# Taking the variance of y straight from the PSUM bank, and sharing the beta row between GpSimd and VectorE

## The chip, the cores and the metric

The program runs on the 8 cores of one Trainium2 chip, one launch, with no traffic between the cores. The metric is device time in microseconds (us) of the slowest core. Every core has a TensorE (matmul), a VectorE, a ScalarE, a GpSimd and a SyncE, which issues the DMAs; SBUF is the working memory, and TensorE writes its results to eight PSUM banks. In the profile's rows the engines are PE, PEld (TensorE's weight loads), DVE (VectorE), ACT (ScalarE), POOL (GpSimd) and SP (SyncE).

## The reference

One transformer block on 2048 tokens of width 512: a scan layer, whose output y (2048 x 2048) is normalised and projected back to width 512, and an MLP behind it. Cut to the part around the change:

```python
def _L0_attn_ref(x, W_in, W_out, gamma, beta, D):
    ...
    y = y * jax.nn.silu(z_t)                      # 2048 tokens x 2048
    mu = y.mean(-1, keepdims=True)
    var = y.var(-1, keepdims=True)
    y = (y - mu) * jax.lax.rsqrt(var + EPS) * gamma + beta
    return y @ W_out.T
...
x = x + ga * _L0_attn_ref(h, ...)                 # gate ga: one value per column
h = _layernorm(x, axis=-1) * (1 + cb) + sb
x = x + gb * _L0_ffn_ref(h, ...)                  # two matmuls with a GELU between
```

## The kernel before

Each core owns 256 tokens, as two row chunks of 128 partitions. All matmuls that matter for accuracy are made of three products of a high and a low part (`w_hi`, `w_lo`, `y_hi`, `y_lo`), so every weight tile is split on the chip: ScalarE casts the high part (`w_hi`, L560), GpSimd or VectorE subtracts it from the raw tile to get the low part (`w_lo`, L479 on GpSimd, L844 on VectorE).

Order is written out by hand, engine by engine: each engine has a program of its own, and semaphores join them. Three stages follow one another. First the 16 pairs of heads (`step(cur, nxt)`), whose y is added up into two PSUM banks as a projection of the y that is not normalised yet. Then a short stage in which that sum becomes the rows of x behind the first layer, and these are normalised: the change lies here. Last the MLP, 16 groups of hidden columns, on TensorE without a break.

The short stage works like this. The mean and the mean of squares of y, per token, stand in PSUM bank 5: 128 partitions, and four columns for each row chunk c, of which column 0 holds the mean and column 2 the mean of squares. TensorE puts them there by small matmuls (L1334) and says so by `ystat_psum`. VectorE copies the eight columns to SBUF (`yst`, L1111), squares the mean (L1114), subtracts it from the mean of squares (L1115, `yvar_ready`); ScalarE takes the root (L748, with EPS as a bias read from the tile `eps_col`); VectorE makes the inverse root (L795 to L798). Then for each chunk it scales the projected rows out of the bank (`t_row`, L1123) and adds the residual rows (`x1`, L1127; the rows call it `x`). Their statistics (L806, L808), a second inverse root and the normalised rows (`xn`, L1142) follow on VectorE, and TensorE transposes `xn` (L1511).

The residual rows `x_beta` are the rows of x, in the tile `xin`, with one row added to all of them: `wb_sum`, the projected beta times the gate. VectorE makes that row in the last step (L1041, `s2_ready`), and GpSimd adds it to both chunks (L519), between the third and the fourth piece of the last weight block that it splits.

TensorE, waiting for `xn`, has filler: 8 small matmuls that sum two modulation rows (L1496, into other columns of bank 5, so they wait until bank 5 has been read), and 17 matmuls whose result nobody reads (`keep_warm`, L1191), which are there to keep it busy.

Of the kernel before, what the change touches and what calls it, by code (L numbers as in the profile page):

```python
# [13 lines left out]
ALU = mybir.AluOpType  # L14
ACT = mybir.ActivationFunctionType
# [14 lines left out]
OC = OWN // P  # L30
# [9 lines left out]
EPS = 1e-5  # L40
# [22 lines left out]
def adaln_block(nc, x, x_earlier, cols, w_blocks, w_out, w_decay, b2, w_mod, out):  # L63
# [3 lines left out]
    with ExitStack() as ctx:  # L67
        def sb(name, shape, dt=F32):
            return ctx.enter_context(nc.sbuf_tensor(name, shape, dt))

        def sem(name):
            return ctx.enter_context(nc.semaphore(name))
# [4 lines left out]
        ps = [ctx.enter_context(nc.psum_tensor(f"bank{i}", [P, 512], F32)) for i in range(8)]  # L77
# [7 lines left out]
        eps_col = sb("eps_col", [P, 1])  # L85
# [38 lines left out]
        wb_sum = sb("wb_sum", [P, E])  # L124
# [18 lines left out]
        yst = sb("yst", [P, OC, 4])  # L143
        yv = sb("yv", [P, 4, OC])
# [20 lines left out]
        x_beta = xin[:, HALO // P:, :]  # L165
# [5 lines left out]
        x_loaded = [sem(f"x_loaded{c}") for c in range(RC)]  # L171
# [40 lines left out]
        out_psum = sem("out_psum")  # L212
        wsums_psum, mrow_psum, mrow_ready, s2_ready, xbeta_ready = \
            (sem(n) for n in ("wsums_psum", "mrow_psum", "mrow_ready", "s2_ready", "xbeta_ready"))
        shifted_psum = sem("shifted_psum")
        ystat_psum, ystat_read, yvar_ready, ystd_ready = \
            sem("ystat_psum"), sem("ystat_read"), sem("yvar_ready"), sem("ystd_ready")
        yrstd_ready = sem("yrstd_ready")
        tables_ready = sem("tables_ready")
        gated, x1_ready, gb2_ready, xout_ready = \  # L220
# [15 lines left out]
        def since(eng, s, value):  # L236

            if value > 0:
                eng.wait_ge(s, value)
# [218 lines left out]
        def _(pool):  # L458
# [13 lines left out]
            def split_low(m, piece):  # L472
                if low_on_vector(m, piece):
                    return
                part = slice(piece * E, (piece + 1) * E)
                raw_here(pool, m, piece)
                high_made(pool, m, piece)
                block_free(pool, m, piece)
                nc.gpsimd.tensor_tensor(w_lo[m % 2][:, part], w_raw[m % 2][:, part],  # L479
                                        w_hi[m % 2][:, part].bitcast(F32), ALU.subtract).then_inc(wlo_pool, 1)  # L480
# [9 lines left out]
            def decayed_c(n):  # L490
                i = n % 2
                pool.wait_ge(cT_ready, n + 1)
                pool.wait_ge(ecum_ready, n + 1)
                since(pool, y_psum, n - 1)
                nc.gpsimd.tensor_tensor(c_dec[i][:], cT[i][:], e_cum[i][:], ALU.mult).then_inc(cdec_ready, 1)  # L495
# [11 lines left out]
            def step(cur, nxt):  # L507
                m = cur + 2
                split_low(m, 0)
                split_low(m, 1)  # L510
                if nxt is not None:
                    decayed_c(nxt)
                split_low(m, 2)
                if nxt is None:

                    pool.wait_ge(s2_ready, 1)
                    for c in range(OC):
                        pool.wait_ge(x_loaded[c + 1], 16)
                        nc.gpsimd.tensor_tensor(x_beta[:, c, :], x_beta[:, c, :], wb_sum[:], ALU.add)\  # L519
                            .then_inc(xbeta_ready, 1)  # L520
                if nxt is not None:

                    i = cur % 2
                    pool.wait_ge(y_ready, cur + 1)
                    pool.wait_ge(zeroed, 7)
                    since(pool, ystats_done, 2 * cur)
                    nc.gpsimd.tensor_tensor(y_sum[:], y_sum[:], y_raw[i][:], ALU.add).then_inc(ystats_done, 1)
                    pool.wait_ge(ysq_ready, cur + 1)
                    nc.gpsimd.tensor_tensor(yy_sum[:], yy_sum[:], y_sq[i][:], ALU.add).then_inc(ystats_done, 1)  # L529
                split_low(m, 3)  # L530
            mixer(step)

            for k in (2, 3):
# [18 lines left out]
        def _(act):  # L552
# [192 lines left out]
            act.wait_ge(y_psum, PAIRS - 1)  # L745
            nc.scalar.copy(minus_means[:], ps[0][:, 0:OWN]).then_inc(mrow_ready, 1)
            act.wait_ge(yvar_ready, 1)
            nc.scalar.activation(yv[:, 1, :], yv[:, 2, :], ACT.Sqrt, bias=eps_col[:]).then_inc(ystd_ready, 1)  # L748

            row_std(1, OC)  # L750
            fetch_table(ACT.Gelu)
# [28 lines left out]
        def _(dve):  # L780
            def chain_on(s):
                count = [0]

                def link(*done):

                    count[0] += len(done)
                    for ins in done:
                        ins.then_inc(s, 1)
                    dve.wait_ge(s, count[0])
                return link  # L790
            link, e_link = chain_on(dve_chain), chain_on(e_chain)
# [315 lines left out]
            step(PAIRS - 1, None)  # L1107


            dve.wait_ge(ystat_psum, 1)  # L1110
            nc.vector.tensor_copy(yst[:], ps[5][:, 0:4 * OC].rearrange("p (c n) -> p c n", c=OC)).then_inc(ystat_read, 1)  # L1111
            dve.wait_ge(ystat_read, 1)
            mean, meansq = yst[:, :, 0], yst[:, :, 2]
            link(nc.vector.tensor_tensor(yv[:, 3, :], mean, mean, ALU.mult))  # L1114
            nc.vector.tensor_tensor(yv[:, 2, :], meansq, yv[:, 3, :], ALU.subtract).then_inc(yvar_ready, 1)  # L1115
            dve.wait_ge(yvar_ready, 1)
            link(nc.vector.tensor_scalar(yv[:, 0, :], yv[:, 2, :], EPS, None, ALU.add))
            dve.wait_ge(ystd_ready, 1)
            inverse_root(link, yv[:, 0, :], yv[:, 1, :], yv[:, 2, :], yv[:, 3, :], (yrstd_ready, 1))
            dve.wait_ge(yrstd_ready, 1)  # L1120
            for c in range(OC):
                dve.wait_ge(shifted_psum, c + 1)
                nc.vector.scalar_tensor_tensor(t_row[:, c, :], ps[6 + c][:], yv[:, 2, c:c + 1], gate_a[:],  # L1123
                                               ALU.mult, ALU.mult).then_inc(gated, 1)
                dve.wait_ge(gated, c + 1)
                dve.wait_ge(xbeta_ready, c + 1)
                nc.vector.tensor_tensor(x1[:, c, :], t_row[:, c, :], x_beta[:, c, :], ALU.add).then_inc(x1_ready, 1)  # L1127

            def mixed_row(c):
# [51 lines left out]
        def _(pe):  # L1181
# [308 lines left out]


            pe.wait_ge(modsum_step, KT * (GB - GA))
            pe.wait_ge(ystat_read, 1)
            for v in (SB, CB):
                for k in range(KT):
                    ins = nc.tensor.matmul(ps[5][:, KT * v + k:KT * v + k + 1], lhsT=mod_sum[v][:, k * P:(k + 1) * P],  # L1496
# [121 lines left out]
```

## Time and profile before

| what | us |
|---|---|
| time before, median of 3 runs (lowest to highest) | 284.66 (283.55 to 284.85) |
| the profiled execution's own time | 282.54 |
| its span on the slowest core, core 2 | 280.8 |
| spans of the eight cores | 276.3 to 280.8 |
| span of the core next to it, core 0 | 279.5 |
| TensorE matmul busy on core 2 | 266.4 (95%) |
| VectorE busy on core 2 | 211.5 (75%) |
| ScalarE busy on core 2 | 150.0 (53%) |
| GpSimd busy on core 2 | 171.0 (61%) |

The profile is of one execution. The median of the three runs lies 2.12 us above that execution's time, and the time lies 1.74 us above the longest span: the span runs from a core's first to its last instruction. A row of the timeline gives the start from the span's begin, the duration and the engine; durations of matmuls overlap, since they are pipelined. A granted clock of 1.00 is TensorE's 2.4 GHz, of 0.50 its 1.2 GHz.

### The profile page before, as it was taken

The numbers are of one execution on the slowest core, as the hardware profiler recorded it, in microseconds if no ns is written. First come the engines' busy times: TensorE is split into PE (matmuls) and PEld (weight loads), VectorE is DVE, ScalarE is ACT, GpSimd is POOL, SyncE is SP. The second block draws the span as 40 slices with busy tenths as digits, with TensorE's granted clock in tenths as the row PEclk, the third lists the DMA queues.
The fourth block names the chain that finished last, engine by engine and source line by source line (L and its number), as shares of the span: only waits on it lengthen the run. The fifth ranks groups of instructions, "written<-read, shape, count | busy, mean of one in ns | idle before, by whom it ended". The sixth has DMA issues, their size and how long they took to land.

```text
span 280.8 us, 6172 instructions; the slowest of 8 cores (276.3 to 280.8 us)
## 1 busy us (share of the span) xinstructions
PE 266.4 (95%) x2068; PEld 235.5 (84%) x2068; DVE 211.5 (75%) x453; ACT 150.0 (53%) x334; POOL 171.0 (61%) x158
## 2 busy tenths in 40 slices
PE   6879999999999999999999999999989799999990
PEld 6456898989989899898998998989967699988980
DVE  5727688878988779798788898877967955685833
ACT  4425655565456565555564654746482347676520
POOL 7017598595785956968759569396598025534230
PEclk9986999999999999999999999999999979999998
DMA  7999438948446976555774654657517302575002
GB/s 151 194 348 292 113 99 196 284 158 210 128 105 166 225 192 178 83 162 179 222 190 112 175 156 86 213 125 137 123 43 139 75 0 77 158 209 155 5 6 81
DMA packets 15253, 41.76 MB, mean 149 GB/s; under 512 B 1840, under 2 KB 6128, under 8 KB 12912
## 3 DMA queue, kind: packets, MB, share of 16 engines
q1 hardware_dynamic: 15216, 41.30, 56.9%
q8 instruction: 19, 0.31, 0.4%
q14 instruction: 18, 0.15, 0.2%
HBM read 40.74 MB, written 0.56 MB: 147 GB/s over the span
## 4 chain that ended last, share of the span: by engine, by line
PE 83%; DVE 8%; DMA 4%; issue 2%; SPq 1%; ACT 1%; DVEq 0%; ACTq 0%
PE bank L1184 17%; PE bank L1186 15%; PE bank L1185 15%; PE bank L1363 4%; DMA w_mod_sb<-w_mod_dram 4%; PE bank L1429 3%; PE bank L1558 3%; PE bank L1436 3%; PE bank L1553 3%; PE bank L1555 3%; PE bank L1430 3%; PE bank L1393 2%; PE bank L1383 2%; PE bank L1376 2%; PE bank L1350 1%
## 5 line engine op out<-in xcount | busy, mean ns | idle before, releaser
L479 POOL TENSOR_TENSOR w_lo<-w_raw,w_hi 128x512 fp32r<-128x512 f32 x84 | 118.5, 1426 | 35.1 <-ACT w_hi L560 33.9
L1184 PE MATMUL bank<-hT_hi,w_hi 128*128 128x256 f32 x312 | 92.6, 297 | 0.0
L1186 PE MATMUL bank<-hT_hi,w_lo 128*128 128x256 f32 x312 | 88.3, 283 | 0.0
L1185 PE MATMUL bank<-hT_lo,w_hi 128*128 128x256 f32 x312 | 88.3, 283 | 0.0
L1184 PEld LDWEIGHTS bank<-hT_hi,w_hi 128*128 128x128 f32 x312 | 59.7, 191 | 5.0 <-issue 2.6
L1185 PEld LDWEIGHTS bank<-hT_lo,w_hi 128*128 128x128 f32 x312 | 59.6, 191 | 0.6
L1186 PEld LDWEIGHTS bank<-hT_hi,w_lo 128*128 128x128 f32 x312 | 59.5, 191 | 0.0
L560 ACT CAST w_hi<-w_raw 128x512 fp32r<-128x512 f32 x96 | 58.3, 618 | 1.6 <-PE bank L1558 1.3
L495 POOL TENSOR_TENSOR c_dec<-cT,e_cum 128x256 f32<-128x256 f32 x16 | 13.8, 862 | 46.1 <-ACT cT L638 44.8
L968 DVE SCALAR_TENSOR_TENSOR wb_sum<-o_raw,col,wb_sum 128x512 f32<-128x512 f32 x16 | 21.9, 1370 | 0.5
L844 DVE TENSOR_TENSOR w_lo<-w_raw,w_hi 128x512 fp32r<-128x512 f32 x12 | 14.5, 1205 | 8.4 <-ACT w_hi L560 8.4
L1184 PE MATMUL bank<-w_hi,hT_hi 128*128 128x256 f32 x64 | 18.3, 285 | 0.0
L1186 PE MATMUL bank<-w_hi,hT_lo 128*128 128x256 f32 x64 | 18.1, 284 | 0.0
L1185 PE MATMUL bank<-w_lo,hT_hi 128*128 128x256 f32 x64 | 18.1, 283 | 0.0
L977 DVE SCALAR_TENSOR_TENSOR dec<-cum_b,cum_s,causal 128x128 f32<-128x128 f32 x60 | 18.0, 357 | 0.0
L625 ACT COPY bT<-bank 128x256 f32<-128x256 f32 x16 | 6.0, 373 | 20.9 <-PE bank L1186 20.9
L964 DVE SCALAR_TENSOR_TENSOR wg_sum<-o_raw,col,wg_sum 128x512 f32<-128x512 f32 x16 | 16.5, 1034 | 0.0
L1191 PE MATMUL bank<-ident,ones 128*128 128x128 f32 x90 | 14.4, 331 | 2.1 <-POOL causal L465 2.1
L1191 PEld LDWEIGHTS bank<-ident,ones 128*128 128x128 f32 x90 | 13.8, 244 | 2.1 <-POOL causal L465 2.1
L1045 DVE TENSOR_TENSOR y_lo<-y_raw,y_hi 128x256 fp32r<-128x256 f32 x16 | 9.5, 594 | 8.0 <-ACT y_hi L704 8.0
L767 ACT ACTIVATE y_raw<-bank,col 128x256 f32<-128x256 f32 x16 | 7.6, 474 | 14.6 <-PE bank L1186 12.2
L529 POOL TENSOR_TENSOR yy_sum<-yy_sum,y_sq 128x256 f32<-128x256 f32 x15 | 15.0, 1002 | 0.0
(198 smaller groups left out, 556.9 us busy)
## 6 DMA issues: line engine op xcount, KB each, us to landing
w_raw<-w_blocks_dram SPq DMA_DIRECT2D x14, 1024.0 KB, 5.9
w_raw<-w_blocks_dram SPq DMA_DIRECT2D x16, 512.0 KB, 5.2
o_raw<-w_out_dram SPq DMA_DIRECT2D x16, 256.0 KB, 5.8
w_mod_sb<-w_mod_dram SPq DMA_DIRECT2D x4, 1024.0 KB, 10.4
cum_b<-cum_rows_scratch SPq DMA_DIRECT2D x30, 128.0 KB, 7.9
w_mod_sb<-w_mod_dram SPq DMA_DIRECT2D x8, 256.0 KB, 9.3
w_raw<-w_blocks_dram SPq DMA_DIRECT2D x8, 256.0 KB, 8.0
xin<-x_dram SPq DMA_DIRECT2D x3, 256.0 KB, 4.5
```

Source lines behind the costliest of these rows:

```text
L479: nc.gpsimd.tensor_tensor(w_lo[m % 2][:, part], w_raw[m % 2][:, part], w_hi[m % 2][:, part].bitcast(F32), ALU.subtract).then_inc(wlo_pool, 1)
L495: nc.gpsimd.tensor_tensor(c_dec[i][:], cT[i][:], e_cum[i][:], ALU.mult).then_inc(cdec_ready, 1)
L529: nc.gpsimd.tensor_tensor(yy_sum[:], yy_sum[:], y_sq[i][:], ALU.add).then_inc(ystats_done, 1)
L560: nc.scalar.copy(w_hi[m % 2][:, part], w_raw[m % 2][:, part]).then_inc(whi_ready, 1)
L844: nc.vector.tensor_tensor(w_lo[m % 2][:, part], w_raw[m % 2][:, part], w_hi[m % 2][:, part].bitcast(F32), ALU.subtract).then_inc(wlo_dve, 1)
L964: nc.vector.scalar_tensor_tensor(wg_sum[:], o_raw[n % 2][:], col[:, COL_GAMMA + n:COL_GAMMA + n + 1], wg_sum[:], ALU.mult, ALU.add).then_i ...
L968: nc.vector.scalar_tensor_tensor(wb_sum[:], o_raw[n % 2][:], col[:, COL_BETA + n:COL_BETA + n + 1], wb_sum[:], ALU.mult, ALU.add).then_inc ...
L977: ins = nc.vector.scalar_tensor_tensor(dec[i][:, a, part], row_of(a, part), cum_s[:, c, 2 * n + a:2 * n + a + 1], causal[:], ALU.subtract, ...
L1184: nc.tensor.matmul(bank, lhsT=hi_l, rhs=hi_r, start=start, stop=False)
L1185: nc.tensor.matmul(bank, lhsT=hi_l, rhs=lo_r, start=False, stop=False)
L1186: return nc.tensor.matmul(bank, lhsT=lo_l, rhs=hi_r, start=False, stop=stop)
L1191: nc.tensor.matmul(bank[:, 0:P], lhsT=ones[:], rhs=ident[:], start=True, stop=True)
```

## The change

Three edits. GpSimd now adds the beta row to chunk 1 alone; VectorE adds it to chunk 0, in front of its wait for the statistics of y. The copy of the eight columns becomes a copy of the two means alone, and the square and the subtraction read their other operand in the PSUM bank; the subtraction takes EPS with it, so ScalarE's root needs no bias tile, and the instruction that added EPS for the inverse root is gone. TensorE's filler in bank 5 waits for the variance (`yvar_ready`), the last reading of that bank, in place of the copy (`ystat_read`).

```diff
@@ GpSimd, last step
                     pool.wait_ge(s2_ready, 1)
-                    for c in range(OC):
-                        pool.wait_ge(x_loaded[c + 1], 16)
-                        nc.gpsimd.tensor_tensor(x_beta[:, c, :], x_beta[:, c, :], wb_sum[:], ALU.add)\
-                            .then_inc(xbeta_ready, 1)
+                    pool.wait_ge(x_loaded[2], 16)
+                    nc.gpsimd.tensor_tensor(x_beta[:, 1, :], x_beta[:, 1, :], wb_sum[:], ALU.add).then_inc(xbeta_pool, 1)
@@ ScalarE
             act.wait_ge(yvar_ready, 1)
-            nc.scalar.activation(yv[:, 1, :], yv[:, 2, :], ACT.Sqrt, bias=eps_col[:]).then_inc(ystd_ready, 1)
+            nc.scalar.activation(yv[:, 1, :], yv[:, 0, :], ACT.Sqrt).then_inc(ystd_ready, 1)
@@ VectorE
+            dve.wait_ge(s2_ready, 1)
+            dve.wait_ge(x_loaded[1], 16)
+            nc.vector.tensor_tensor(x_beta[:, 0, :], x_beta[:, 0, :], wb_sum[:], ALU.add).then_inc(xbeta_ready, 1)
             dve.wait_ge(ystat_psum, 1)
-            nc.vector.tensor_copy(yst[:], ps[5][:, 0:4 * OC].rearrange("p (c n) -> p c n", c=OC)).then_inc(ystat_read, 1)
-            dve.wait_ge(ystat_read, 1)
-            mean, meansq = yst[:, :, 0], yst[:, :, 2]
-            link(nc.vector.tensor_tensor(yv[:, 3, :], mean, mean, ALU.mult))
-            nc.vector.tensor_tensor(yv[:, 2, :], meansq, yv[:, 3, :], ALU.subtract).then_inc(yvar_ready, 1)
-            dve.wait_ge(yvar_ready, 1)
-            link(nc.vector.tensor_scalar(yv[:, 0, :], yv[:, 2, :], EPS, None, ALU.add))
+            stats = ps[5][:, 0:4 * OC].rearrange("p (c n) -> p c n", c=OC)
+            nc.vector.tensor_copy(yst[:, :, 0], stats[:, :, 0]).then_inc(ymean_ready, 1)
+            dve.wait_ge(ymean_ready, 1)
+            link(nc.vector.tensor_tensor(yv[:, 3, :], yst[:, :, 0], stats[:, :, 0], ALU.mult))
+            nc.vector.scalar_tensor_tensor(yv[:, 0, :], stats[:, :, 2], EPS, yv[:, 3, :], ALU.add, ALU.subtract)\
+                .then_inc(yvar_ready, 1)
             dve.wait_ge(ystd_ready, 1)
...
-                dve.wait_ge(xbeta_ready, c + 1)
+                dve.wait_ge(*((xbeta_ready, 1) if c == 0 else (xbeta_pool, 1)))
@@ TensorE
             pe.wait_ge(modsum_step, KT * (GB - GA))
-            pe.wait_ge(ystat_read, 1)
+            pe.wait_ge(yvar_ready, 1)
```

VectorE's queue at the end of the last step, before the change: the beta row `wb_sum`, the low part of y, and then the statistics of y up to the first scaled rows. Each row gives the line, the operation, output and inputs (`bank` is a PSUM bank), the shape, and the semaphores waited for.

```order
L1041 TENSOR_TENSOR wb_sum<-bank,gate_a 128x512 [waits wsums_psum,gate_step]
L1045 TENSOR_TENSOR y_lo<-y_raw,y_hi 128x256 [waits out_psum,yhi_ready,y_ready]
L1111 COPY yst<-bank 128x8 [waits ystat_psum]
L1114 TENSOR_TENSOR yv<-yst 128x2 [waits ystat_read]
L1115 TENSOR_TENSOR yv<-yst,yv 128x2 [waits dve_chain]
L1117 TENSOR_SCALAR yv<-yv 128x2 [waits yvar_ready]
L795 RECIPROCAL yv<-yv 128x2 [waits ystd_ready,dve_chain]
L796 TENSOR_TENSOR yv<-yv 128x2 [waits dve_chain]
```

The same place of VectorE's queue in the changed kernel, whose line numbers differ by one or so.

```order
L1040 TENSOR_TENSOR wb_sum<-bank,gate_a 128x512 [waits wsums_psum,gate_step]
L1044 TENSOR_TENSOR y_lo<-y_raw,y_hi 128x256 [waits out_psum,yhi_ready,y_ready]
L1111 TENSOR_TENSOR xin<-xin,wb_sum 128x512 [waits x_loaded1,s2_ready]
L1114 COPY yst<-bank 128x2 [waits ystat_psum]
L1116 TENSOR_TENSOR yv<-yst,bank 128x2 [waits ymean_ready]
L1117 SCALAR_TENSOR_TENSOR yv<-bank,yv 128x2 [waits dve_chain]
L794 RECIPROCAL yv<-yv 128x2 [waits ystd_ready]
L795 TENSOR_TENSOR yv<-yv 128x2 [waits dve_chain]
```

A 512-column addition has come in between the low part of y and the copy; the square and the variance have a bank among their inputs; the addition of EPS has gone.

GpSimd's queue at the end of the last step before the change: pieces of the last weight block (`w_lo`) and the two additions to `xin`, and behind them the low part of the MLP's input (`hT_lo`).

```order
L479 TENSOR_TENSOR w_lo<-w_raw,w_hi 128x512 [waits halo_psum,whi_ready,group_loaded1_0] x2
L479 TENSOR_TENSOR w_lo<-w_raw,w_hi 128x512 [waits cT_psum,whi_ready,group_loaded1_1]
L519 TENSOR_TENSOR xin<-xin,wb_sum 128x512 [waits x_loaded1,s2_ready]
L519 TENSOR_TENSOR xin<-xin,wb_sum 128x512 [waits x_loaded2]
L479 TENSOR_TENSOR w_lo<-w_raw,w_hi 128x512 [waits zT_psum,whi_ready,group_loaded1_1]
L487 TENSOR_TENSOR hT_lo<-h_raw,hT_hi 128x256 [waits zT_psum,hraw_ready,hhi_ready] x2
```

The same place in the changed kernel.

```order
L480 TENSOR_TENSOR w_lo<-w_raw,w_hi 128x512 [waits halo_psum,whi_ready,group_loaded1_0] x2
L480 TENSOR_TENSOR w_lo<-w_raw,w_hi 128x512 [waits cT_psum,whi_ready,group_loaded1_1]
L519 TENSOR_TENSOR xin<-xin,wb_sum 128x512 [waits x_loaded2,s2_ready]
L480 TENSOR_TENSOR w_lo<-w_raw,w_hi 128x512 [waits zT_psum,whi_ready,group_loaded1_1]
L488 TENSOR_TENSOR hT_lo<-h_raw,hT_hi 128x256 [waits zT_psum,hraw_ready,hhi_ready] x2
```

One addition has left, so the last piece of weights stands directly behind the other one.

## Rows read from the trace of the kernel before

**Rows 1.** Chain of waits, slowest core, short stage: start, duration, engine, tile, line.
```profile
213.93 0.18 DVE yst L1111
214.13 1.20 DVE yv L1114
215.35 1.20 DVE yv L1115
216.58 0.30 ACT yv L748
216.97 0.18 DVE yv L795
217.76 0.76 DVE t_row L1123
224.22 1.84 PE bank L1511 x8
```

**Rows 2.** Timeline of VectorE: start, duration, line, operation, tiles, shapes, [idle before].
```profile
204.13 0.43 DVE L1045 TENSOR_TENSOR y_lo<-y_raw,y_hi 128x256 fp32r<-128x256 f32 x1 [0.53 <-ACT y_hi L704]
...
211.44 0.68 DVE L1041 TENSOR_TENSOR wb_sum<-bank,gate_a 128x512 f32<-128x512 f32 x1
212.05 0.88 DVE L1045 TENSOR_TENSOR y_lo<-y_raw,y_hi 128x256 fp32r<-128x256 f32 x1
...
217.17 0.16 DVE L796 TENSOR_TENSOR yv<-yv 128x2 f32<-128x2 f32 x1
```

**Rows 3.** Timeline of GpSimd, the same stretch.
```profile
211.19 1.46 POOL L479 TENSOR_TENSOR w_lo<-w_raw,w_hi 128x512 fp32r<-128x512 f32 x1
212.61 1.46 POOL L519 TENSOR_TENSOR xin<-xin,wb_sum 128x512 f32<-128x512 f32 x1
214.03 1.27 POOL L519 TENSOR_TENSOR xin<-xin,wb_sum 128x512 f32<-128x512 f32 x1
```

**Rows 4.** Instructions of one line: durations in ns, lowest/median/highest.
```profile
L844 DVE TENSOR_TENSOR w_lo<-w_raw,w_hi x12: 692/1312/1347, 233.5 to 265.4; 128x512 fp32r<-128x512 f32 x12
```

**Rows 5.** Timelines of GpSimd and VectorE, two subtractions on each at once.
```profile
227.22 0.73 POOL L487 TENSOR_TENSOR hT_lo<-h_raw,hT_hi 128x256 fp32r<-128x256 f32 x1 [10.69 <-DVE h_raw L858]
227.90 0.92 POOL L487 TENSOR_TENSOR hT_lo<-h_raw,hT_hi 128x256 fp32r<-128x256 f32 x1
...
227.46 0.77 DVE L836 TENSOR_TENSOR hT_lo<-h_raw,hT_hi 128x256 fp32r<-128x256 f32 x1
```

**Rows 6.** Timeline of ScalarE: a root without a bias tile.
```profile
210.48 0.20 ACT L569 ACTIVATE table_out<-mean_w 128x2 f32<-128x2 f32 x1
```

**Rows 7.** Timelines of VectorE and GpSimd in an earlier step, 512 columns on both.
```profile
117.17 1.32 DVE L964 SCALAR_TENSOR_TENSOR wg_sum<-o_raw,col,wg_sum 128x512 f32<-128x512 f32 x1
...
117.90 1.74 POOL L479 TENSOR_TENSOR w_lo<-w_raw,w_hi 128x512 fp32r<-128x512 f32 x1
```

**Rows 8.** Timeline of TensorE: bank 5 filler, last filler matmul, transposes of xn.
```profile
216.50 1.84 PE L1496 MATMUL bank<-ones,e_hT 128*128 128x1 f32 x16
...
221.97 0.28 PE L1191 MATMUL bank<-ident,ones 128*128 128x128 f32 x1
224.22 1.19 PE L1511 MATMUL bank<-ident,xn 128*128 128x128 f32 x5 [1.98 <-DVE xn L1142]
```

**Rows 9.** Stretches, core 2: busy PE, PEld, DVE, ACT, POOL (instructions), granted clock, DMA.
```profile
224.00:228.00 4.00, 3.78 (x19) 3.81 (x20) 2.86 (x7) 2.06 (x5) 0.78 (x2) 0.57 0.00 0
235.00:270.00 35.00, 35.00 (x221) 31.38 (x220) 23.12 (x32) 22.35 (x46) 14.73 (x12) 1.00 0.44 121
```

**Rows 10.** The first of these stretches on core 4.
```profile
224.00:228.00 4.00, 4.00 (x24) 4.00 (x23) 3.55 (x6) 1.62 (x4) 1.60 (x2) 0.57 0.00 0
```

**Rows 11.** Chain of waits, end of the short stage, core 2.
```profile
229.16 0.62 PE bank L1262 x3
```

**Rows 12.** Chain of waits, transposes to the same place, core 0.
```profile
223.72 1.08 PE bank L1511 x8
...
228.11 0.62 PE bank L1262 x3
```

More of the change, by code:

```diff
@@ L214, in adaln_block @@
             (sem(n) for n in ("wsums_psum", "mrow_psum", "mrow_ready", "s2_ready", "xbeta_ready"))
+        xbeta_pool = sem("xbeta_pool")
         shifted_psum = sem("shifted_psum")
-        ystat_psum, ystat_read, yvar_ready, ystd_ready = \
-            sem("ystat_psum"), sem("ystat_read"), sem("yvar_ready"), sem("ystd_ready")
+        ystat_psum, ymean_ready, yvar_ready, ystd_ready = \
+            sem("ystat_psum"), sem("ymean_ready"), sem("yvar_ready"), sem("ystd_ready")
         yrstd_ready = sem("yrstd_ready")
```

## Prediction

> **What bounds the kernel now.** I read the chain of waits of the slowest core first, to find what holds the end of the short stage, then VectorE's and GpSimd's timelines beside each other, then what stands behind. The profiled execution took 282.54 us and its longest span, on core 2, is 280.8. Up to 213.9 us and again from 229 us the chain is mostly TensorE. Between them it is VectorE [rows 1]: the copy of the statistics at 213.93, the square at 214.13, the subtraction at 215.35, the root on ScalarE at 216.58, the inverse root from 216.97, the first scaled rows at 217.76, the transposes on TensorE at 224.22. What the reader is to see is that two instructions on 2 columns take 1.20 us each, where another product of the same shape takes 0.16 (L796 [rows 2]).
>
> The reason shows on GpSimd [rows 3]. Its second addition to `xin` runs from 214.03 to 215.30, and the square, with two inputs in SBUF, ends with it (215.33). The subtraction behind it takes as long. The low part of y is a larger case: alone it takes 0.43 us, but at 212.05 it took 0.88 and ended at 212.93, 0.28 behind the GpSimd piece that ended at 212.65 [rows 2, 3]. So it began to run about 0.15 before that recorded end, and the GpSimd instruction behind it was stretched in turn, to 1.46 from 1.27. By contrast L1041, of 512 columns with one input in a PSUM bank, ran at 211.44 in the middle of that GpSimd piece in 0.68 us, which is what 512 columns take alone (0.692 at the lowest [rows 4]). Two SBUF inputs on VectorE wait for the running GpSimd subtraction or addition; one SBUF input and one bank do not. They take turns: of two on either engine [rows 5], VectorE's first ended at 228.23, 0.28 behind GpSimd's first (227.95), and GpSimd's second ended at 228.82, stretched to 0.92 from 0.73.
>
> **The change, part by part**, in core 2's times.
>
> *VectorE's addition to chunk 0.* It is issued behind the low part of y, at about 212.9, with `s2_ready` long there (L1041 ended at 212.12). GpSimd has its own addition, to chunk 1, queued since 212.61; by the taking of turns that goes first and ends at 214.07. VectorE's then runs from 0.15 before that, for 0.69: it ends at 214.07 + 0.54 = 214.61. If it went ahead of GpSimd it would end at 213.6, before the statistics are there; if it had to let GpSimd's next piece pass too, at 215.84 (a rival, below). I take 214.61, since turns is what rows 2, 3 and 5 show.
>
> *Copy, square, variance.* Queued behind that addition is the whole chain of the statistics. An instruction that doesn't need its predecessor starts 0.07 before its end (L1041 to L1045), so the copy starts at 214.54 instead of 213.93: 0.61 late. It takes 0.17, the square starts 0.03 later, at 214.74, and now reads one bank. A two-column product with a bank is not in the trace; the bounds are 0.16, as L796, and a wait for GpSimd's piece (a rival). By L1041 I take 0.16, and the same for the variance at 214.93, which ends at 215.09. Before, the subtraction ended at 216.55. Addition of EPS: it ran beside the root, so nothing is gained on the path.
>
> *The root.* With the bias tile it took 0.30; an activation of the same shape without one takes 0.20 [rows 6]. Bounds 0.20 and 0.30, taken 0.20. It starts 0.03 behind the variance, at 215.12, ends at 215.32, and the reciprocal starts 0.10 later, as before (216.88 to 216.97): 215.42.
>
> *The inverse root.* From the reciprocal to the scaled rows is 0.79 [rows 1]: 216.21. Its second instruction, at 215.62, has two SBUF inputs again. GpSimd's last piece of weights is then just ending: it is issued at 214.03, and pieces that let a 512-column instruction of VectorE in between take 1.74 [rows 7], so it ends at 215.77 and gives way at 215.62. Bounds for this wait: 0 and 0.15; I take 0. Behind it GpSimd has nothing until `hT_lo`.
>
> The scaled rows move from 217.76 to 216.21: **1.55 us earlier**. As a sum: 0.61 lost to the addition, 1.04 won at the square, 1.04 at the subtraction (1.20 to 0.16 each), 0.10 at the root, less 0.02 of rounding.
>
> *What waits for it.* TensorE's filler in bank 5 now waits for the variance, 215.09; it began at 216.50 [rows 8], since TensorE's own projections stand ahead, so this wait costs nothing, up to 1.41 us of lateness. Those projections have to be there for the second scaled rows too, which move to 217.61, behind them as well. From the filler's start to the end of `keep_warm` (222.25) TensorE is busy; then it waited 1.98 for `xn`. With `xn` 1.55 earlier the transposes start at 222.67, and 0.42 of that idle time is left: all of the gain passes, and up to 1.97 could. Behind that everything is set by VectorE and ScalarE relative to `xn`, and in the MLP TensorE is busy 35.00 of 35 us [rows 9], so nothing gives the gain back.
>
> *The clock.* In 224 to 228 us core 2 was granted a mean of 0.57, that is 1.2 GHz for most of it, after the idle time of 1.98 us [rows 9]; so was core 4 [rows 10]. From the start of the transposes to the end of L1262 core 2 took 5.56 us (224.22 to 229.78 [rows 11]) where core 0 took 5.01 (223.72 to 228.73 [rows 12]): 0.55 dearer. With 0.42 us of idle time in place of 1.98 the fall may not come. Bounds 0 and 0.55. It can only count where the slowest core had it, as in the profile; of the timed runs there is no record, so I take 0.2, nearer to nothing.
>
> Sum: 282.54 - 1.55 - 0.2 = 280.8 for the profiled execution. The median of the runs shown lies 2.12 above that execution; the same sum from it is 284.66 - 1.75 = **282.9**.
>
> *A rule of the skill against this change.* What the rows show is that the copy into SBUF is where the two waits come from: behind it both inputs lie in SBUF, and both instructions end with GpSimd's [rows 1, 3]. The Trainium skill, page "VectorE: DVE Perf Modes", section "Rules for kernel authors", says of elementwise work on a matmul's output to take the slower rate from PSUM, or to copy it to SBUF first if many operations follow. By that rule the copy of all the columns would stay; then the square would wait for GpSimd's piece to 215.77, the scaled rows would come at about 217.1, and the time would be 284.0. By the rows it is 282.9.
>
> **The rivals.**
>
> *Forms with a bank wait too.* If the 2-column square waits for GpSimd although one input is in the bank, it ends with the piece at 215.79, the variance at 215.98 instead of 215.09: 0.66 gained, 284.0. Against it stands L1041. That row is of 512 columns, though, and no bank-reading form with EPS in it stands in these rows.
>
> *GpSimd goes first twice.* If the VectorE addition also lets the last weights piece pass, that piece ends at 215.30 (214.03 + 1.27), the addition at 215.84, everything 1.23 later: 0.32 gained, 284.3. For it: both GpSimd instructions are queued back to back. Against it: rows 2, 3 and 5.
>
> *Slower.* The same place, with the piece at the long 1.74 of rows 7: the addition ends at 216.31, 1.70 later than forecast, and the scaled rows at 217.91, 0.15 later than before: 284.8. It turns at an addition that ends behind 216.16 (214.61 + 1.55). The filler then starts 0.3 late, within TensorE's 1.98.
>
> *Hidden anyway.* Something beyond the short stage, a weight load or a split, keeps its own time and the MLP starts no earlier: 284.7. Against it: no idle TensorE in the MLP, and chains there that are all TensorE.
>
> **How the numbers follow.** Forecast 0.72, bank forms wait 0.08, GpSimd twice 0.08, slower 0.05, hidden 0.07. About 0.5% (1.4 us) is what a measurement of this kernel can tell from no change. The forecast's own range is 284.66 - 1.55 - 0.55 = 282.6 to 284.66 - 1.40 = 283.3 (the clock falls anyway and the inverse root waits 0.15), and the runs before spread by 1.3 us, mostly downwards from the median. With the first two rivals inside, and below it some of that spread, the range is 281.8 to 284.4. The gain stands close above the bound: of the forecast's 0.72 I give 0.54 to faster by over 0.5% and 0.18 to within it. The rivals are all within it, but a slower one in an unlucky set of runs could pass it: faster 0.54, same 0.40, slower 0.06.
>
> **What would show it.** VectorE's addition to `xin` ending 0.5 to 0.6 us behind GpSimd's one; square and variance at about 0.16 us; the root at about 0.2; the scaled rows 1.5 us sooner behind L1041's start (before: 217.76 - 211.44 = 6.32; now about 4.8); TensorE's wait for `xn` down to 0.4; the granted clock in the transposes at 1.00. It is wrong if the addition lasts over 2 us, if the square takes over 0.5, or if the scaled rows come sooner and the transposes don't.

## The result and the profile after

The changed kernel takes 282.05 us (median of 8 runs, 280.89 to 282.74) and the kernel before, on the same chip, 284.38 us (8 runs, 283.55 to 285.43): a ratio of 0.9916, 95% interval 0.9892 to 0.9941, so 0.6 to 1.1% faster. The forecast was 282.9. Two more sets of runs gave 0.9869 (0.9786 to 0.9953) and 0.9943 (0.9918 to 0.9967). Some of the medians below contain executions in which a whole die was held at a lower clock; the ratios leave those out, so the two need not agree. The profiled execution of the changed kernel took 281.64 us; its longest span is 279.9, on core 0.

Core 0 stands for all eight here: in every one of them the steps below lie within 0.02 us of the same distance behind the start of `wb_sum`. This is its timeline (start, duration, engine, line, operation, tiles, shapes, idle time before and what ended it), which answers to [rows 2, 3, 8]:

```profile
211.44 0.68 DVE L1040 TENSOR_TENSOR wb_sum<-bank,gate_a 128x512 f32<-128x512 f32 x1
...
212.61 1.47 POOL L519 TENSOR_TENSOR xin<-xin,wb_sum 128x512 f32<-128x512 f32 x1
212.85 1.77 DVE L1111 TENSOR_TENSOR xin<-xin,wb_sum 128x512 f32<-128x512 f32 x1
214.03 1.72 POOL L480 TENSOR_TENSOR w_lo<-w_raw,w_hi 128x512 fp32r<-128x512 f32 x1
...
214.55 0.15 DVE L1114 COPY yst<-bank 128x2 f32<-128x2 f32 x1
214.73 0.16 DVE L1116 TENSOR_TENSOR yv<-yst,bank 128x2 f32<-128x2 f32 x1
214.92 0.16 DVE L1117 SCALAR_TENSOR_TENSOR yv<-bank,yv 128x2 f32<-128x2 f32 x1
...
215.12 0.20 ACT L747 ACTIVATE yv<-yv 128x2 f32<-128x2 f32 x1 [1.63 <-DVE yv L1117]
215.35 0.17 DVE L794 RECIPROCAL yv<-yv 128x2 f32<-128x2 f32 x1 [0.27 <-ACT yv L747]
215.56 0.21 DVE L795 TENSOR_TENSOR yv<-yv 128x2 f32<-128x2 f32 x1
...
216.19 0.75 DVE L1124 SCALAR_TENSOR_TENSOR t_row<-bank,yv,gate_a 128x512 f32<-128x512 f32 x1
216.47 1.84 PE L1497 MATMUL bank<-ones,e_hT 128*128 128x1 f32 x16
...
222.65 1.06 PE L1512 MATMUL bank<-ident,xn 128*128 128x128 f32 x8 [0.44 <-DVE xn L1143]
```

The reader is to see four things. VectorE's own addition, L1111, waits for GpSimd's running one (it ends at 214.62, 0.54 behind 214.08) and GpSimd's next piece is stretched to 1.72. The square and the variance, right beside that GpSimd piece, take 0.16 each, where they took 1.20 [rows 1]. The scaled rows start at 216.19, 4.75 behind `wb_sum`, where it was 217.76 - 211.44 = 6.32. And the transposes wait 0.44 for `xn` instead of 1.98. They stand 11.21 behind `wb_sum`, before 224.22 - 211.44 = 12.78: the whole of the 1.57 us arrives.

The chain of waits of the same core (start, duration, engine, tile, line), for [rows 1, 11, 12]:

```profile
212.85 1.77 DVE xin L1111
216.19 0.76 DVE t_row L1124
...
222.65 1.08 PE bank L1512 x8
...
227.04 0.62 PE bank L1263 x3
```

The small statistics have gone from the chain, and in their place stands the addition. From the transposes to the end of L1263 it takes 5.01 us, what core 0 took before [rows 12] and core 2 did not [rows 11]. Now stretches of core 0, with the busy times of PE, PEld, DVE, ACT and POOL, the granted clock, the DMA share and GB/s:

```profile
223.00:227.00 4.00, 3.19 (x26) 2.78 (x24) 3.56 (x6) 1.63 (x4) 1.61 (x2) 1.00 0.00 0
237.50:252.50 15.00, 15.00 (x86) 13.66 (x85) 9.81 (x14) 10.01 (x20) 5.92 (x6) 0.81 0.53 175
255.00:270.00 15.00, 15.00 (x97) 13.58 (x97) 8.63 (x14) 7.85 (x16) 6.08 (x5) 1.00 0.11 36
```

In the transposes the clock is 1.00, on all eight cores; before it was 0.57 on cores 2 and 4 [rows 9, 10]. But inside the MLP cores 0 and 1 were granted 0.81 for 15.1 us, and cores 4 to 7 for 7.0 to 7.6 us. From the start of the transposes to the end of the last matmul cores 2 and 3, which had no such stretch, took 49.65 us, cores 0 and 1 51.4, cores 4 to 7 50.4 to 50.5. The slowest cores of the two profiles, core 2 before and core 0 now, both start `wb_sum` at 211.44, so their difference can be added up: 1.57 less to the transposes; 1.17 more from there to the end of the last matmul (51.37 against 50.20: the stretch at 0.81 costs 1.7, and the 0.54 that core 2 lost at the low clock is gone); 0.50 less behind the last matmul (5.83 against 6.33). Together that is 0.9 us less, where the chain alone is 1.57 shorter. The profiles of the repetitions below have no such stretch.

### The profile page after: what moved, and what is told of

The parts are those of the page before. It is cut to its first block, busy times and chain, and to the rows that moved or that the text cites. A ratio compares the mean times of both kernels' runs of the same rounds, so it can differ in the third digit from the quotient of the medians.

```text
span 279.9 us, 6171 instructions; the slowest of 8 cores (275.1 to 279.9 us)
## 1 busy us (share of the span) xinstructions
PE 266.6 (95%) x2068; PEld 235.3 (84%) x2068; DVE 210.6 (75%) x453; ACT 150.6 (54%) x334; POOL 171.1 (61%) x157
## 4 chain that ended last, share of the span: by engine, by line
PE 81%; DVE 9%; DMA 4%; issue 2%; SPq 1%; ACT 1%; DVEq 0%; ACTq 0%
PE bank L1185 17%; PE bank L1187 15%; PE bank L1186 15%; DMA w_mod_sb<-w_mod_dram 4%; PE bank L1364 4%; PE bank L1554 3%; PE bank L1430 3%; PE bank L1556 3%; PE bank L1559 3%; PE bank L1437 3%; PE bank L1394 2%; PE bank L1431 2%; PE bank L1384 2%; PE bank L1377 2%; PE bank L1351 1%
## 5 line engine op out<-in xcount | busy, mean ns | idle before, releaser
L496 POOL TENSOR_TENSOR c_dec<-cT,e_cum 128x256 f32<-128x256 f32 x16 | 14.4, 897 | 45.6 <-ACT cT L637 44.3
L843 DVE TENSOR_TENSOR w_lo<-w_raw,w_hi 128x512 fp32r<-128x512 f32 x12 | 13.4, 1119 | 9.5 <-ACT w_hi L559 9.5
L963 DVE SCALAR_TENSOR_TENSOR wg_sum<-o_raw,col,wg_sum 128x512 f32<-128x512 f32 x16 | 18.0, 1123 | 0.0
L1192 PE MATMUL bank<-ident,ones 128*128 128x128 f32 x90 | 13.8, 322 | 2.1 <-POOL causal L466 2.1
L1154 DVE TENSOR_TENSOR y_lo<-y_raw,y_hi 128x256 fp32r<-128x256 f32 x16 | 7.5, 471 | 10.2 <-ACT y_hi L771 8.6
L1044 DVE TENSOR_TENSOR y_lo<-y_raw,y_hi 128x256 fp32r<-128x256 f32 x16 | 9.0, 564 | 8.0 <-ACT y_hi L703 8.0
```

Source lines behind the costliest of these rows:

```text
L843: nc.vector.tensor_tensor(w_lo[m % 2][:, part], w_raw[m % 2][:, part], w_hi[m % 2][:, part].bitcast(F32), ALU.subtract).then_inc(wlo_dve, 1)
L963: nc.vector.scalar_tensor_tensor(wg_sum[:], o_raw[n % 2][:], col[:, COL_GAMMA + n:COL_GAMMA + n + 1], wg_sum[:], ALU.mult, ALU.add).then_i ...
L1192: nc.tensor.matmul(bank[:, 0:P], lhsT=ones[:], rhs=ident[:], start=True, stop=True)
```

## The experiments

The theory: VectorE's instructions with two SBUF inputs wait for a running GpSimd addition or subtraction, those with a bank among their inputs (bank forms, for short) don't; the change takes two such waits of 1.04 out and puts one of 0.6 in. Against it stood that GpSimd merely runs out of work earlier, that the small forms are slow by themselves, that TensorE's idle time or its clock is what pays, or that the time doesn't follow the short stage at all. Distances are from the start of `wb_sum`, core 0, unless it says otherwise.

**The changed kernel again**, in a second set of runs.

> The changed kernel once more, beside the runs below. Theory (turns between VectorE and GpSimd): the first scaled rows start 4.75 us behind the start of the wb_sum instruction on every core, 1.57 us sooner than before, and the transposes run at a granted clock of 1.00; the time falls by 1.57 us plus up to 0.55 for the clock, a ratio of 0.993 to 0.9945. Rival (something beyond this stage also became faster): the ratio stays near 0.9916 and the stretch from the transposes to the last matmul is shorter than 49.66 us.

Measured: 279.04 us (6 runs, 278.37 to 281.04), ratio 0.9869 (0.9786 to 0.9953). Scaled rows at 4.75, transposes at 11.21, on all eight cores; 49.63 to 49.67 us from there to the last matmul. The steps repeat to 0.02 us; the time of an execution doesn't.

**Both additions back on GpSimd**, with the bank forms kept:

```diff
-                    pool.wait_ge(x_loaded[2], 16)
-                    nc.gpsimd.tensor_tensor(x_beta[:, 1, :], x_beta[:, 1, :], wb_sum[:], ALU.add)...
+                    for c in range(OC):
+                        pool.wait_ge(x_loaded[c + 1], 16)
+                        nc.gpsimd.tensor_tensor(x_beta[:, c, :], x_beta[:, c, :], wb_sum[:], ALU.add)...
...
-            nc.vector.tensor_tensor(x_beta[:, 0, :], x_beta[:, 0, :], wb_sum[:], ALU.add)...
```

> Of the change only the statistics: they are read from the bank and EPS is folded in, but both additions to xin stay on GpSimd. Theory (an instruction of VectorE with two SBUF inputs waits for the running GpSimd one, and they take turns): copy, square and variance end 3.05 us behind the start of the wb_sum instruction, the reciprocal starts at 3.3, but its square (two SBUF inputs) waits for GpSimd's second addition to about 3.9 and the next product for the last piece of weights to about 5.1; the scaled rows start at 5.3, 1.0 us sooner than before, 0.57 later than with the whole change. Ratio about 0.9965. Rival (the moved addition is a mere delay of 0.6 us, its place on GpSimd does no harm): scaled rows at 4.15, ratio 0.992 or less.

Measured: 280.66 us, ratio 0.9945 (0.9895 to 0.9996). Its timeline:

```profile
210.11 0.68 DVE L1041 TENSOR_TENSOR wb_sum<-bank,gate_a 128x512 f32<-128x512 f32 x1
...
211.28 2.69 POOL L519 TENSOR_TENSOR xin<-xin,wb_sum 128x512 f32<-128x512 f32 x2
...
213.61 0.38 DVE L796 TENSOR_TENSOR yv<-yv 128x2 f32<-128x2 f32 x1
...
213.93 1.26 POOL L479 TENSOR_TENSOR w_lo<-w_raw,w_hi 128x512 fp32r<-128x512 f32 x1
214.02 1.19 DVE L797 SCALAR_TENSOR_TENSOR yv<-yv 128x2 f32<-128x2 f32 x1
...
215.44 0.75 DVE L1122 SCALAR_TENSOR_TENSOR t_row<-bank,yv,gate_a 128x512 f32<-128x512 f32 x1
```

Square and variance are at 0.16 again, 0.6 sooner than in the changed kernel; but now GpSimd is still busy when the inverse root comes. The first two instructions behind the reciprocal have two SBUF inputs, end with GpSimd's instructions (213.99 beside 213.97, 215.21 beside 215.19) and take 0.38 and 1.19. The scaled rows come at 5.33, 1.0 of the 1.57 us. So the bank forms alone move the wait to the next pair of SBUF inputs, and moving one addition to VectorE, 0.6 dear by itself, is worth 0.6, since with it GpSimd's last piece ends at 4.31, while the inverse root's first product runs. These are distances; the ratios of this kernel and of the changed one overlap.

**The addition shared, the old statistics kept:**

```diff
-            nc.vector.tensor_copy(yst[:, :, 0], stats[:, :, 0])...
-            link(nc.vector.tensor_tensor(yv[:, 3, :], yst[:, :, 0], stats[:, :, 0], ALU.mult))
-            nc.vector.scalar_tensor_tensor(yv[:, 0, :], stats[:, :, 2], EPS, yv[:, 3, :], ALU.add, ALU.subtract)...
+            nc.vector.tensor_copy(yst[:], ps[5][:, 0:4 * OC]...)
+            link(nc.vector.tensor_tensor(yv[:, 3, :], mean, mean, ALU.mult))
+            nc.vector.tensor_tensor(yv[:, 2, :], meansq, yv[:, 3, :], ALU.subtract)...
```

> Of the change only the shared addition: VectorE adds the beta row to chunk 0, GpSimd to chunk 1; the statistics go through SBUF copies as before. Theory: the copy starts at 3.1 us behind the start of wb_sum, the square waits for GpSimd's last piece of weights to 4.3, the subtraction takes 0.16, the root 0.3, and the scaled rows start at 5.7, 0.6 us sooner than before; ratio about 0.998. Rival (the gain is that GpSimd has less to do): scaled rows within 0.2 us of the whole change, 4.75 to 4.95. Rival (the bank-reading forms are all of the gain): scaled rows at 6.9, 0.6 later than before.

Measured: 281.77 us, ratio 0.9979 (0.9945 to 1.0014). Timeline:

```profile
209.72 0.68 DVE L1040 TENSOR_TENSOR wb_sum<-bank,gate_a 128x512 f32<-128x512 f32 x1
...
212.31 1.72 POOL L480 TENSOR_TENSOR w_lo<-w_raw,w_hi 128x512 fp32r<-128x512 f32 x1
...
213.01 1.04 DVE L1116 TENSOR_TENSOR yv<-yst 128x2 f32<-128x2 f32 x1
...
214.08 0.16 DVE L1117 TENSOR_TENSOR yv<-yst,yv 128x2 f32<-128x2 f32 x1
...
215.46 0.75 DVE L1125 SCALAR_TENSOR_TENSOR t_row<-bank,yv,gate_a 128x512 f32<-128x512 f32 x1
```

The square waits for GpSimd's piece (214.05 beside 214.03), the subtraction finds GpSimd without work and takes 0.16. Scaled rows at 5.74. This is the kernel by the rule that the prediction weighed (the Trainium skill, page "VectorE: DVE Perf Modes", section "Rules for kernel authors", whose second choice is to copy to SBUF first if many operations follow). The forecast by that rule was scaled rows at about 217.1 - 211.44 = 5.66 and 284.0 us, 0.66 below before; measured are 5.74 and a ratio that is worth 0.6 us, with an interval from 1.6 faster to 0.4 slower. Here, beside a busy GpSimd, the measured distances decide against the copy: 0.99 us of chain. The time alone doesn't, since this interval overlaps those of the changed kernel.

**No addition at all, old statistics** (the kernel before without the beta row). If the two waits are GpSimd's doing, they go when GpSimd is idle, with no edit to VectorE:

```diff
-                    for c in range(OC):
-                        pool.wait_ge(x_loaded[c + 1], 16)
-                        nc.gpsimd.tensor_tensor(x_beta[:, c, :], x_beta[:, c, :], wb_sum[:], ALU.add)...
+                    pass
```

> The kernel before without GpSimd's two additions (the beta row is left out of the result; the additions are not done anywhere). Theory: with GpSimd idle when they are issued, the square and the subtraction of the old form, both inputs in SBUF, take 0.16 us each instead of 1.19, and the scaled rows start 4.25 us behind the start of wb_sum instead of 6.33. Rival (the old form is slow by itself, for instance because it reads what the instruction ahead has just written): 1.2 us each as before.

Measured, a single execution: 279.48 us; scaled rows at 4.25. Timeline:

```profile
208.07 4.09 POOL L479 TENSOR_TENSOR w_lo<-w_raw,w_hi 128x512 fp32r<-128x512 f32 x3
...
209.54 0.68 DVE L1037 TENSOR_TENSOR wb_sum<-bank,gate_a 128x512 f32<-128x512 f32 x1
...
212.22 0.16 DVE L1110 TENSOR_TENSOR yv<-yst 128x2 f32<-128x2 f32 x1
...
212.41 0.16 DVE L1111 TENSOR_TENSOR yv<-yst,yv 128x2 f32<-128x2 f32 x1
...
213.79 0.75 DVE L1119 SCALAR_TENSOR_TENSOR t_row<-bank,yv,gate_a 128x512 f32<-128x512 f32 x1
```

GpSimd ends at 212.16, and behind it the same two instructions, old form, two SBUF inputs, take 0.16 instead of 1.20. That they are slow by themselves has fallen; the cause is the neighbour.

**No two SBUF inputs anywhere in the chain:** both additions on GpSimd, the statistics read from the bank as in the changed kernel, and the variance and two products of the inverse root kept in a bank (`in_bank`, three pairs of columns of bank 3; ScalarE's root reads the variance there), so that no small instruction has two SBUF inputs. Only the inverse root is shown.

```diff
-            inverse_root(link, yv[:, 0, :], yv[:, 1, :], yv[:, 2, :], yv[:, 3, :], (yrstd_ready, 1))
+            link(nc.vector.reciprocal(yv[:, 2, :], yv[:, 1, :]))
+            link(nc.vector.scalar_tensor_tensor(in_bank[:, 1, :], yv[:, 2, :], -0.5, in_bank[:, 0, :], ALU.mult, ALU.mult))
+            link(nc.vector.tensor_tensor(in_bank[:, 2, :], in_bank[:, 1, :], yv[:, 2, :], ALU.mult))
+            nc.vector.scalar_tensor_tensor(yv[:, 2, :], in_bank[:, 2, :], 1.5, yv[:, 2, :], ALU.add, ALU.mult)...
```

> Both additions stay on GpSimd, the statistics are read from the bank, and the variance and two products of the inverse root are written into PSUM bank 3, so that no instruction between the copy and the scaled rows has two SBUF inputs. Theory: nothing there waits for GpSimd, each takes about 0.16 us, the scaled rows start 4.1 us behind wb_sum, 0.65 sooner than with the whole change; the sum into x of chunk 0 then waits for the last piece of weights, and the transposes start when the filler of TensorE ends, about 1.9 us sooner than before. Ratio about 0.991 to 0.9935. Rival (forms that write or read a bank twice in a chain are slower): each 0.25 us or more, scaled rows at 4.5 or later.

Measured: 279.46 us (6 runs, 278.76 to 281.25), ratio 0.9877 (0.9797 to 0.9956). Timeline:

```profile
210.91 0.68 DVE L1041 TENSOR_TENSOR wb_sum<-bank,gate_a 128x512 f32<-128x512 f32 x1
...
214.40 0.17 DVE L1120 SCALAR_TENSOR_TENSOR bank<-yv,bank 128x2 f32<-128x2 f32 x1
...
214.60 0.17 DVE L1121 TENSOR_TENSOR bank<-bank,yv 128x2 f32<-128x2 f32 x1
214.73 1.27 POOL L479 TENSOR_TENSOR w_lo<-w_raw,w_hi 128x512 fp32r<-128x512 f32 x1
214.81 0.16 DVE L1122 SCALAR_TENSOR_TENSOR yv<-bank,yv 128x2 f32<-128x2 f32 x1
...
215.15 0.75 DVE L1127 SCALAR_TENSOR_TENSOR t_row<-bank,yv,gate_a 128x512 f32<-128x512 f32 x1 [0.18 <-PE bank L1443]
```

With GpSimd busy throughout, its last two instructions undisturbed at 1.27, every small instruction takes 0.16 to 0.17. That agrees with the Trainium skill, page "GPSIMD Engine Reference", section "8. Key points", which names VectorE instructions with two SBUF inputs, besides those in a 2-port perf mode, as the ones that contend with GpSimd. Scaled rows at 4.23, and there it ends: they now wait 0.18 for TensorE's projection, so the next bound is reached. The sum into `x` behind them, expected to wait for GpSimd's last piece, starts only as that piece ends (215.93 beside 216.00) and takes its usual 0.69. Transposes at 10.69, 0.52 sooner than in the changed kernel; yet the time is not below the 279.04 us of the changed kernel run beside it.

**The same with 14 filler matmuls, and the changed kernel a third time**, on another chip. With 17 the filler ended 0.09 behind the start of the transposes and might have held them up. The edits: `WARM_NORM`, the number of filler matmuls, from 17 to 14; the changed kernel beside it without an edit.

> The kernel that keeps the small statistics in a bank (both additions on GpSimd, bank forms throughout), with 14 filler matmuls in place of 17, since with 17 the filler ended only when the transposes could begin. Theory: scaled rows 4.2 us behind the beta row's start, transposes 10.65 to 10.7 behind it, 0.3 us of idle TensorE, no clock of 0.5 in the transposes; 0.5 us less than the changed kernel beside it, so a ratio lower by 0.002. Rival (the filler had not held up the transposes, and the ends of the executions decide): the two ratios overlap, and the transposes stand where they stood with 17.

> The changed kernel once more, beside the next one on the same chip. Theory: first scaled rows 4.75 us behind the start of VectorE's beta row, transposes 11.2 behind it, 49.65 us from the transposes to the last matmul where no stretch at 0.81 falls in. Ratio to before 0.987 to 0.994, as both times so far. Rival (the gain beyond the chain's 1.57 us is a matter of single executions): ratio 0.994, the 1.57 us alone.

Measured: 280.21 us, ratio 0.9931 (0.9909 to 0.9952), and 280.68 us, ratio 0.9943 (0.9918 to 0.9967), beside 282.34 of before in 23 runs (281.42 to 284.30), the steadiest set of all. For the 14:

```profile
215.36 0.75 DVE L1127 SCALAR_TENSOR_TENSOR t_row<-bank,yv,gate_a 128x512 f32<-128x512 f32 x1 [0.20 <-PE bank L1443]
...
221.82 1.07 PE L1515 MATMUL bank<-ident,xn 128*128 128x128 f32 x8 [0.57 <-DVE xn L1146]
```

The transposes stand at 10.69 with 14 as with 17, so the filler had not held them up; TensorE's idle time is 0.57 where 0.3 was expected. The theory's 0.5 us is there in the medians (0.47), but the intervals overlap: not told apart. The changed kernel's 282.34 - 280.68 = 1.66 us is about the chain's 1.57; the interval is 0.9 to 2.3.

**TensorE's idle time, put back and taken away.** First the changed kernel with a filler shorter by 7 matmuls, then the kernel before with one longer by 7:

```diff
-WARM_ROWS, WARM_COLUMNS, WARM_NORM, WARM_HIDDEN = 20, 3, 17, 5
+WARM_ROWS, WARM_COLUMNS, WARM_NORM, WARM_HIDDEN = 20, 3, 10, 5
...
-WARM_ROWS, WARM_COLUMNS, WARM_NORM, WARM_HIDDEN = 20, 3, 17, 5
+WARM_ROWS, WARM_COLUMNS, WARM_NORM, WARM_HIDDEN = 20, 3, 24, 5
```

> The changed kernel with 10 filler matmuls in front of the transposes instead of 17, so that TensorE idles about 2.1 us there again, as before the change. Theory (idle time makes the clock fall): the granted clock falls to 0.5 in the transposes on some cores, as on 2 of 8 before, the stretch from the transposes to the last matmul is up to 0.55 us longer on these, and the time is 0 to 0.55 us above the changed kernel's. Rival (the fall has nothing to do with it): no core at 0.5 in that stretch, time as the changed kernel's.

> The kernel before with 24 filler matmuls instead of 17, so that TensorE idles about 0.3 us instead of 2.0 and nothing else moves. Theory: no core falls to 0.5 in the transposes, and the time is 0 to 0.55 us below that of before, ratio 0.998 to 1.000. If it is lower still (0.997 or less), the clock has the larger part of what the change gained beyond the 1.57 us of VectorE's chain.

Measured: 284.73 us (280.34 to 311.09), ratio 0.9990 (0.9940 to 1.0039) for the shorter; 282.03 us, ratio 1.0013 (0.9992 to 1.0034) for the longer. Of the shorter, TensorE's first transposes on cores 0 and 2:

```profile
221.00 1.06 PE L1512 MATMUL bank<-ident,xn 128*128 128x128 f32 x8 [1.96 <-DVE xn L1143]
...
221.53 1.06 PE L1512 MATMUL bank<-ident,xn 128*128 128x128 f32 x8 [1.96 <-DVE xn L1143]
```

and the same stretch on these cores in turn:

```profile
221.00:225.00 4.00, 4.00 (x23) 4.00 (x24) 3.41 (x7) 1.85 (x5) 1.56 (x2) 0.62 0.00 0
...
221.00:225.00 4.00, 3.14 (x26) 2.96 (x26) 3.41 (x9) 2.37 (x7) 1.03 (x2) 1.00 0.00 0
```

Both cores were idle for 1.96 us; one fell to 1.2 GHz and one didn't. In all it fell on 5 of 8 cores, before on 2 of 8, with idle times of 1.96 to 2.03 us on all sixteen. In the ten other profiles these idle times are 0 to 1.45 us, and none of their 80 cores fell to 1.2 GHz there. What a fall costs, transposes to last matmul: 49.83 to 50.05 us on cores 0, 1 and 4 against 49.63 to 49.66 on cores 2, 3 and 5, so 0.2 to 0.4 us. (Cores 6 and 7, which fell too, were granted 0.81 through the MLP of this execution and can't be compared.) The longer filler shows the other side:

```profile
222.90 1.06 PE L1511 MATMUL bank<-ident,xn 128*128 128x128 f32 x8 [0.45 <-DVE xn L1142]
```

The idle time is 0.41 to 0.47 on all cores, no core falls, the scaled rows stay at 6.32 to 6.35, and the time stays where it was: the interval leaves at most 0.2 us of gain. That the change pays through TensorE's idle time or clock, beyond these 0.2 us, has fallen. The shorter filler's own time is inconclusive; its interval holds everything from 1.7 us faster than before to 1.1 slower.

**The root with its bias tile again**, in the changed kernel (EPS then counts twice):

```diff
-            nc.scalar.activation(yv[:, 1, :], yv[:, 0, :], ACT.Sqrt).then_inc(ystd_ready, 1)
+            nc.scalar.activation(yv[:, 1, :], yv[:, 0, :], ACT.Sqrt, bias=eps_col[:]).then_inc(ystd_ready, 1)
```

> The changed kernel with the bias tile given to the root again (EPS is then counted twice in it). Theory: the root takes 0.30 instead of 0.20 us; the square in the inverse root no longer meets the end of GpSimd's piece, so it takes 0.16 instead of 0.21; the scaled rows start 0.05 us later, 4.80 behind wb_sum. Rival: the root is as short with the tile, and the start stays at 4.75.

Measured, a single execution: 278.72 us, which is not read here. Timeline:

```profile
213.09 0.29 ACT L747 ACTIVATE yv<-yv,eps_col 128x2 f32<-128x2 f32 x1 [1.63 <-DVE yv L1117]
...
213.61 0.16 DVE L795 TENSOR_TENSOR yv<-yv 128x2 f32<-128x2 f32 x1
```

The root is 0.09 longer, yet the scaled rows come only 0.04 later, at 4.79. The product behind it, 0.21 in the changed kernel, is back at 0.16, since it no longer meets the end of GpSimd's piece. Dropping the bias tile was worth 0.04 and not the 0.10 of the forecast, because 0.05 turned into a wait for GpSimd.

## Why the prediction was right, and the term that was not borne out

*VectorE's addition*: forecast to end 0.54 behind GpSimd's; it does (214.62 to 214.08), by turns. The rivals that had it let a second GpSimd piece pass, at 284.3 and 284.8, have fallen. *Copy, square, variance*: forecast 0.16 each in the bank form, variance done at 215.09 - 211.44 = 3.65 behind `wb_sum`; measured 0.16 and 215.08 - 211.44 = 3.64. The rival that bank forms wait too (284.0) has fallen, most plainly where GpSimd works through the whole chain and nothing waits for it.

*The root*: 0.20 as forecast. *The inverse root*: forecast without a wait, bounds 0 and 0.15; measured 0.05, the product's 0.21. *Scaled rows*: forecast 4.77 behind `wb_sum`, measured 4.75, that is 1.57 sooner for a forecast of 1.55. *What waits for it*: TensorE's idle time forecast at 0.42, measured 0.40 to 0.47; the filler's new wait is hidden, as it was said. The rival that the gain is hidden anyway (284.7) has fallen too: from the transposes to the end of the last matmul it takes 49.64 to 49.66 us on undisturbed cores, before as after, so the MLP gives nothing back in this kernel.

*The clock*: this is the term that isn't borne out as a time. The fall behind the idle time is gone, as forecast. Its price was read from core 2 alone, at 0.55; core 4 of the same profile fell as low and lost 0.18 (49.84 against 49.66), and six cores with the same idle time didn't fall at all. Taking the fall away without moving the chain shortens the time by at most 0.2 us, so the 0.2 of the sum is the upper edge of what can be there.

*The sum*: 1.75 forecast. By the medians it was 2.33 where the forecast was made and 1.66 in the steadiest set, and the first ratio's interval, 1.7 to 3.1 us of 284.38, just holds 1.75 and lies above the chain's 1.57. The mechanism's own range, 282.6 to 283.3 or a gain of 1.40 to 2.10, doesn't hold the 282.05 and the 2.33; only the stated range does, which was widened by the spread of the runs, so there is luck in how near the time came. For the profiled execution the sum gave 280.8, and it took 281.64, with the stretch at 0.81 that no term has. The chain accounts for 1.57 us and is shown. What lies beyond is not: it is of the size by which single executions differ, in ways that no step of the change explains (last section). The two repeated sets bracket the first one, so I leave it there.

## What to carry to other kernels

A tiny VectorE instruction that takes a microsecond is to be looked up against GpSimd's timeline first. If it ends when a GpSimd instruction ends, it may be waiting for that one: here, leaving one of its inputs in a PSUM bank removed the wait at no price (0.16 to 0.17 us in either form), and copying that input out of the bank was what brought it in. Undoing one such wait moves it to the next instruction with two SBUF inputs, so follow the chain to where GpSimd runs out of work, or keep all of the small values in a bank. A gain of half a per cent is better read from the distance between two instructions, which repeats to 0.02 us, than from times that spread by more than 1 us.

## What the runs showed that was not expected

*The end of an execution has two lengths.* Where all else is equal, spans still differ by about 1.7 us. The changed kernel's third profile, the last matmul on core 0 and on core 3:

```profile
271.49 0.40 PE L1559 MATMUL bank<-w_hi,y_lo 128*128 128x512 f32 x1
...
271.59 0.40 PE L1559 MATMUL bank<-w_hi,y_lo 128*128 128x512 f32 x1
```

and the spans of the two:

```profile
core 0: 276.7 us, clock 0.993
...
core 3: 278.6 us, clock 0.989
```

The last matmuls are 0.1 us apart, the ends 1.9. SyncE had issued its last store at 274.96 on core 0 and at 274.65 on core 3, so the difference arises behind the issue of the stores. From the last matmul to the end it takes either about 4.5 to 5.2 us or about 5.5 to 7.0, with the last stores in between. One core of eight was of the long kind here, six in the profile of the changed kernel first shown, all eight in both profiles of the kernel with no two SBUF inputs: there the matmuls of core 0 ended at 271.27, sooner than here, and its span was 277.8, longer. The slowest core sets the time, so one long end is enough. With 14 filler matmuls that is where the 0.5 us went: against the changed kernel's third profile the slowest core gains 0.54 up to the transposes and loses 0.44 behind the last matmul (7.04 against 6.60). In the pair before it both slowest cores have a long end, and there `wb_sum` itself starts 0.60 later (210.91 against 210.31), which no step of the change touches; within one execution that start differs from core to core by up to 3.9 us (208.39 to 212.32 in the kernel with the shared addition alone). What decides the kind of an end, or that start, was not found.

*Stretches of 0.81 in the MLP.* Of the three profiles of the changed kernel only the first has them, with TensorE busy 15.00 of 15 us, and cost 1.7 us on the cores with 15.1 us of it and 0.8 on those with 7 to 7.6.

*0.35 us more at the end of the MLP* in the kernel with the old statistics and the shared addition: 49.99 to 50.03 us from the transposes to the last matmul on all eight cores, against 49.65. The last low part of the hidden columns there starts 0.45 behind the cast that it needs, released by TensorE, where in the changed kernel it starts 0.08 behind it. The clock is 1.00, so the MLP's own order can take back some of a gain; why it did in that kernel alone stays open.
